# The first layer's attention of a four-layer decoder: heads on 32-row tiles, two at a time in pairs of banks, in place of keys spread over zero blocks

## The chip, the cores and the metric

The kernel runs on all eight cores of one Trainium2 chip. Time is device microseconds of the slowest core, from one launch. A core has five engines with queues of their own: TensorE (PE), VectorE (DVE), ScalarE (ACT), GpSimd (POOL) and SyncE (SP, which here only issues transfers). They meet through semaphores.

## What is computed

Four decoder blocks, one after the other, on x of shape 2 x 512 x 128. Each has causal or full self-attention, cross-attention to a short context and a feed-forward part. The change touches the first block's self-attention: 16 heads of 8 channels over 512 tokens, causal.

```python
h = _layernorm(x, ln1_w, ln1_b)
qkv = (h @ qkv_w + qkv_b).reshape(B, T, 3, H, HD)
attn = jnp.einsum('bhtd,bhsd->bhts', q, k) * scale
attn = jnp.where(causal[None, None], neg, attn)
attn = jax.nn.softmax(attn, axis=-1)
sa = jnp.einsum('bhts,bhsd->bhtd', attn, v).transpose(0, 2, 1, 3).reshape(B, T, C)
```

## The kernel before

Each core takes one batch item, and four cores share one; three of the four blocks are worked on in full by every core, and the last block on the core's own 128 tokens. Nothing crosses between cores.

The first attention goes by groups u = 0 to 3 of four heads (G0 = 4). One projection gives the keys of a group as 128 rows, 32 for each head: the 8 channels three times over, as parts cut so that reduced-precision matmuls (fp32r) keep their accuracy, and rows for the token mask and the row maximum. ScalarE writes a cut copy (k_high0) and a turned, scaled one (k_turned0), and VectorE joins the two (k_part, L1027). Queries go the same way (q_high0, q_turned0, q_part).

A score matmul must see one head's 32 rows alone. The kernel before gets this with zero blocks: KZ holds, for each group of a ring of three (RING) and each head, a 128-row block in which only that head's rows are not zero. GpSimd and VectorE zero KZ at the start (L632, L1402). For group 0 VectorE writes the four blocks itself (first_keys, L1034); for the others SP spreads the joined keys with four DMAs (spread_keys, L436), and TensorE waits for them at the first round of a group (kz_done, in row_max0, L1488). Every matmul of scores and of maxima then uses all 128 rows of the array.

Two kinds of products follow. The **rounds** (row_max0, MAXIMA0) give unscaled scores of query tile t against keys 0 to t, plus a diagonal matmul that adds the causal mask; VectorE reduces each round to row maxima (maxima0). Eleven rounds a group: tile 0 for all heads in one bank, tile 1 for two heads at a time, tiles 2 and 3 for one head at a time. Four banks are used in turn, and a round waits for the reduction three rounds back. The maxima are transposed (turn_max0) and added to the queries (build_maxima0, into QM). The **steps** k = 0 to 5 (scores0, SCORES0) give the scores of key tile s, keys on partitions: tiles 0 and 1 in two steps of two heads, tiles 2 and 3 in one step of four. ScalarE takes the exponentials (exps0, L694), GpSimd zeroes the upper triangle (zero_diagonal), and TensorE weights the values (weighted0: 32 output rows a head, four heads side by side). Scores use banks S0 and S0+1 only, so step k+1 waits for the exponentials of step k, except in the last group, which has M0 and M0+1 in turn.

The order on TensorE is written out by hand (L2121 to L2177). In step k of group u stand the scores, then rounds of group u+1 (ROUNDS_AT), the projections of group u+2, and the weighted values of group u-1 (WEIGHTED_AT). Ahead of the loop: k_proj0(0), q_proj0(0), values0, seven idle matmuls (idle_ones, which keep TensorE active), the rounds of group 0 with the projections of group 1 between, turn_max0(0). values0 (L1550) waits for four transfers of weights (w0_loaded), which SP issues once x and the first query weights have landed. VectorE's order (L1402 to L1446) answers to it. It begins with the norm, the conversion of the token mask (L1409, which k_proj0(0) waits for) and two bf16 copies.

In the later layers row_max, turn_max (L1653) and build_maxima (L1242) do the like for pairs of heads of 64 channels; there the two heads of a pair stand on rows 0 to 63 and 64 to 127 and write two banks.

## Time and profile before

| | us |
|---|---|
| three timed runs | 486.85, 485.2, 486.83 (median 486.83) |
| the profiled execution | 488.97 |
| span of its slowest core, core 3 | 487.2 |
| spans of the other seven | 478.7 to 481.8 |
| TensorE busy on core 3 | 445.6 (91%) |
| VectorE, ScalarE, GpSimd busy | 308.3, 242.2, 224.7 |

A span runs from a core's first instruction to its last; the execution's time has something around it. A row in order of time gives the start, the duration of the group of like instructions, the engine, the line, output and inputs, how many (x4), and in brackets the idle time before and who ended it. For a matmul the stationary operand's rows and columns stand first (128*128), then the moving operand's. Durations of matmuls overlap: the distance between two starts is what one costs.

### The profile page before, as it was taken

The numbers are of one execution on the slowest core, as the hardware profiler recorded it, in microseconds if no ns is written. First come the engines' busy times: TensorE is split into PE (matmuls) and PEld (weight loads), VectorE is DVE, ScalarE is ACT, GpSimd is POOL, SyncE is SP. The second block draws the span as 40 slices with busy tenths as digits, with TensorE's granted clock in tenths as the row PEclk, the third lists the DMA queues.
The fourth block names the chain that finished last, engine by engine and source line by source line (L and its number), as shares of the span: only waits on it lengthen the run. The fifth ranks groups of instructions, "written<-read, shape, count | busy, mean of one in ns | idle before, by whom it ended". The sixth has DMA issues, their size and how long they took to land.

```text
span 487.2 us, 7557 instructions; the slowest of 8 cores (478.7 to 487.2 us)
## 1 busy us (share of the span) xinstructions
PE 445.6 (91%) x2846; PEld 287.5 (59%) x2846; DVE 308.3 (63%) x687; ACT 242.2 (50%) x406; POOL 224.7 (46%) x215
## 2 busy tenths in 40 slices
PE   6679999998899999999899899999999899999777
PEld 5445564687655444553578654444553578877655
DVE  5667763564777777752775877777752775777632
ACT  2326665254455566653154455566653154466622
POOL 5531335432155778888232255778888232100000
PEclk9598999989899999999999999999999999999999
DMA  2332720200440000002200340000000000200000
GB/s 48 124 97 52 185 92 1 87 0 17 145 143 0 1 0 2 2 0 88 80 8 2 92 141 1 0 1 1 1 0 2 1 0 2 66 0 2 1 0 7
DMA packets 11015, 18.20 MB, mean 37 GB/s; under 512 B 1379, under 2 KB 9284, under 8 KB 10308
## 3 DMA queue, kind: packets, MB, share of 16 engines
q1 hardware_dynamic: 10400, 17.46, 12.1%
q8 instruction: 23, 0.38, 0.3%
q10 hardware_dynamic: 548, 0.26, 0.2%
q14 instruction: 12, 0.10, 0.1%
q0 software_dynamic: 32, 0.00, 0.0%
HBM read 16.87 MB, written 0.07 MB: 35 GB/s over the span
## 4 chain that ended last, share of the span: by engine, by line
PE 64%; DVE 17%; ACT 6%; POOL 5%; issue 4%; DMA 3%; SPq 0%; ACTq 0%; DVEq 0%; POOLq 0%
PE ps L1691 10%; PE ps L1672 7%; PE ps L1649 3%; DVE mcol L1240 2%; PE ps L1711 2%; PE ps L1526 2%; PE ps L1576 2%; PE ps L1903 2%; POOL Psum L598 2%; PE ps L1885 2%; PE ps L1927 2%; PE ps L1464 2%; PE ps L2031 2%; PE ps L2017 2%; PE ps L1499 2%
## 5 line engine op out<-in xcount | busy, mean ns | idle before, releaser
L840 ACT ACTIVATE room<-ps 128x1024 f32<-128x1024 f32 x64 | 65.6, 1025 | 64.9 <-PE ps L1678 33.3
L1240 DVE TENSOR_REDUCE mcol<-ps 128x2 f32<-128x1024 f32 x64 | 77.7, 1222 | 28.1 <-PE ps L1649 27.3
L497 POOL TENSOR_TENSOR rstd<-veps,mhalf 128x2 f32<-128x2 f32 (+1 forms) x22 | 15.3, 694 | 122.5 <-DVE veps L1015 122.3
L598 POOL TENSOR_TENSOR Psum<-Psum,room 128x1024 f32<-128x1024 f32 x28 | 66.7, 2381 | 2.0
L1691 PE MATMUL ps<-room,V 128*64 128x512 f32 x256 | 62.4, 606 | 0.0
L594 POOL TENSOR_TENSOR Psum<-room 128x1024 f32<-128x1024 f32 x16 | 38.1, 2382 | 38.8 <-PE ps L1711 19.5
L1672 PE MATMUL ps<-QK,KD 64*128 64x512 f32 x192 | 34.0, 431 | 1.6 <-ACT room L840 1.3
L1672 PE MATMUL ps<-QK 64*128 64x512 f32 x192 | 34.5, 409 | 0.9 <-ACT Um L753 0.9
L1464 PE MATMUL ps<-ones_r 128*128 128x512 f32 x106 | 32.0, 441 | 1.1 <-POOL ones_r L481 1.1
L1691 PEld LDWEIGHTS ps<-room,V 128*64 128x64 f32 x256 | 15.3, 136 | 28.5 <-issue 25.5
L1649 PE MATMUL ps<-QK 64*128 64x512 f32 x128 | 27.9, 437 | 4.2 <-DVE QM L1244 2.5
L707 ACT ACTIVATE room<-ps 128x1024 f32<-128x1024 f32 (+2 forms) x24 | 21.1, 882 | 19.4 <-PE ps L1526 19.4
L1251 DVE STREAM_TRANSPOSE O_l<-ps 128x256 f32<-128x256 f32 x16 | 7.2, 450 | 31.0 <-PE ps L1711 31.0
L1672 PEld LDWEIGHTS ps<-QK 64*128 64x128 f32 x192 | 16.9, 184 | 15.4 <-issue 11.4
L1464 PEld LDWEIGHTS ps<-ones_r 128*128 128x128 f32 x106 | 20.7, 205 | 6.7 <-issue 2.0
L611 POOL TENSOR_TENSOR room<-O_l,spread 128x512 f32<-128x512 f32 x14 | 18.0, 1286 | 13.0 <-DVE spread L1267 6.5
L1672 PEld LDWEIGHTS ps<-QK,KD 64*128 64x128 f32 x192 | 15.3, 185 | 13.8 <-ACT room L840 9.3
L1649 PEld LDWEIGHTS ps<-QK 64*128 64x128 f32 x128 | 12.3, 183 | 16.0 <-issue 14.3
L1499 PE MATMUL ps<-QK,QX0s 128*128 128x128 f32 (+3 forms) x64 | 18.7, 385 | 2.4 <-DMA QK<-hTl 2.4
L517 POOL TENSOR_TENSOR pool_pad<-mhalf 128x1 f32<-128x1 f32 x16 | 3.2, 200 | 38.4 <-ACT room L707 38.4
L603 POOL TENSOR_TENSOR QK<-K_step,KD 128x384 fp32r<-128x384 f32 x16 | 16.1, 1008 | 9.0 <-ACT KD L825 9.0
L571 POOL TENSOR_TENSOR late<-late,crec 128x512 f32<-128x512 f32 x12 | 12.3, 1046 | 14.8 <-DVE crec L1133 14.8
(271 smaller groups left out, 1013.1 us busy)
## 6 DMA issues: line engine op xcount, KB each, us to landing
wraw<-in_w_attn SPq DMA_DIRECT2D x3, 1024.0 KB, 6.2
wx<-in_w_cross SPq DMA_DIRECT2D x3, 1024.0 KB, 8.8
wc<-in_w_ctx SPq DMA_DIRECT2D x3, 768.0 KB, 5.8
wf<-in_w_ff SPq DMA_DIRECT2D x3, 768.0 KB, 6.1
wvo_even<-in_w_attn SPq DMA_DIRECT2D x2, 1024.0 KB, 6.9
room<-in_w_attn SPq DMA_DIRECT2D x1, 1024.0 KB, 6.1
wf<-in_w SPq DMA_DIRECT2D x1, 768.0 KB, 5.6
QK<-hTl SPq DMA_DIRECT2D x12, 64.0 KB, 2.0
```

The source lines that it names most:

```text
L594: pool.tensor_tensor(Psum[:, :, :], Pt[:, c % 2, 0, :, :], Pt[:, c % 2, 1, :, :], ALU.add)\
L598: pool.tensor_tensor(Psum[:, :, :], Psum[:, :, :], Pt[:, c % 2, s, :, :], ALU.add)\
L603: pool.tensor_tensor(QK[:, c % RING, KLO, 128:T], K_step[:, c % 2, :], KD[:, c % 2, :].bitcast(f32), ALU.subtract).then_inc(kd_lo, 1)
L611: pool.tensor_tensor(On[:, c % PAIRS, :], Osb, spread[:, :], ALU.mult).then_inc(o_norm, 1)
L707: act.activation(dst, src, ACT.Exp, scale=SCALE0).then_inc(s0_exp, 1)
L840: act.activation(Pt[:, c % 2, s, :, :], ps[:, S0:S0 + 2, :], ACT.Exp, scale=SCALE).then_inc(s_exp, 1)
L1240: dve.tensor_reduce(mcol[:, :, t], ps[:, bank:bank + 2, :], X, ALU.max, negate=True).then_inc(d_max, 1)
L1464: pe.matmul(ps[:, bank, :].rearrange("p (n r) -> p n r", n=TB), ones_r[:, :], ones_r[:, :].unsqueeze(1).to_broadcast([128, TB, 128]), star ...
L1499: pe.matmul(ps[:, bank, n * w:n * w + w], QX0[u % 2][:, t * 128:w], KZ[:, u % RING, j, 0:w], start=n == 0, stop=False, skip_group_check=True)
L1649: mm = pe.matmul(ps[:, row_max_bank(c, t) + e, :], q[own, QHI, t * 128:(t + 1) * 128], q[own, KHI, :], start=True, stop=True)
L1672: mm = pe.matmul(ps[:, S0 + e, :], k_part[own, :], q[own, q_part, :], start=n + s == 0, stop=n == 2 and s > 0, skip_group_check=True)
L1691: mm = pe.matmul(ps[own, O_BANK, :], V[:, c % 2, s, own], Pt[:, c % 2, s, e, :], start=s == 0, stop=s == TB - 1)
```

## The change

Keys are no longer spread. KX0 holds the joined keys, one block a group, and each matmul of scores or rounds takes the 32 rows of its head from keys and queries alone (head_rows), so that heads use different row groups of the array. They go two at a time, each into its own bank of a pair. MAXIMA0 becomes eight rounds (tile t, two lower or two upper heads), each with two diagonal matmuls, in two bank pairs: a round waits for the reduction two rounds back. VectorE reduces two banks at once. Steps 4 and 5, with four heads in two banks, put other work between their lower and upper heads, and the upper ones wait for the lower (s0_lower): transposes of maxima or a round in group 0, weighted values in groups 1 and 2, the transposes of the sums in group 3. The zero blocks, their memsets, spread_keys and its DMAs go. SP's loads of later weights wait for k0_done. Vpad's memset moves ahead of the norm. The first queries' cut copy moves from ScalarE to VectorE. Two rounds go ahead of values0, with twelve idle matmuls in front. In the later layers the turned maxima go into bank F1.

```diff
-MAXIMA0 = ((0, ALL), (1, LOWER), (1, UPPER), *((2, (j,)) for j in range(G0)), *((3, (j,)) for j in range(G0)))
+MAXIMA0 = tuple((t, heads) for t in range(TB) for heads in (LOWER, UPPER))
-KEYS_AT = 4
+KEYS_AT = 5
-ROUNDS_AT = ((1, 2, 3), (4, 5, 6), (7, 8), (9, 10), (), (11,))
-WEIGHTED_AT = (((), (), (0,), (1,), (2, 3), ()), ((), (0, 1), (2, 3), (), (), ()))
+ROUNDS_AT = ((1, 2, 3), (4, 5), (6,), (7,), (), (8,))
+WEIGHTED_AT = (((), (), (0,), (1,), (), ()), ((), (0, 1), (2, 3), (), (), ()))
...
-        KZ = QK
-        XH, KX0 = hTh[:, :], hTl[:, :]
+        KX0 = [QK[:, u, 0, :] for u in range(RING)]
+        XH = hTh[:, :]
...
-            return ((M0, M0 + 1, S0, S0 + 1) if r < ROUNDS0 else (M0, M0 + 1, F0, F1))[r % 4]
+            return (M0, S0 if r < ROUNDS0 else F0)[r % 2]
...
+        def head_rows(j):
+            return slice(32 * j, 32 * j + 32)
...
-            def spread_keys(u):
-
-                sp.wait_ge(k0_done, u + 1)
-                sp.wait_ge(zeroed_kz, 1)
-                if u >= RING:
-                    sp.wait_ge(s0_exp, step0(u - RING + 1, 0))
-                for j in range(G0):
-                    own = slice(32 * j, 32 * j + 32)
-                    sp.dma_start(KZ[own, u % RING, j, :].bitcast(f32), KX0[own, :].bitcast(f32)).then_inc(kz_done, 16)
-
-            for u in range(1, NG):
-                spread_keys(u)
-                if u == 1:
-                    qk_weights(0)
-                if u == 2:
-                    vectors(0)
-                    vectors(1)
-                    vo_weights(0)
+            sp.wait_ge(k0_done, 2)
+            qk_weights(0)
+            sp.wait_ge(k0_done, 3)
+            vectors(0)
+            vectors(1)
+            vo_weights(0)
+            sp.wait_ge(k0_done, 4)
...
+            pool.memset(Vpad[:, :, :, :], 0.0).then_inc(zeroed_v, 1)
...
+                shifts(1)
...
-            pool.memset(Vpad[:, :, :, :], 0.0).then_inc(zeroed_v, 1)
-            for u in range(1, RING):
-                pool.memset(KZ[:, u, :, :].bitcast(f32), 0.0).then_inc(zeroed_kz, 1)
             values0()
-            shifts(1)
...
-                if u >= 1:
-                    act.wait_ge(k0_done, u + 1)
-                high, bank = (XH_first, S0) if u == 0 else (XH, X_BANK)
-                act.activation(high, ps[:, bank, :], ACT.Identity, bias=wqk[:, u, 256:257])
+                act.wait_ge(k0_done, u + 1)
+                act.activation(XH, ps[:, X_BANK, :], ACT.Identity, bias=wqk[:, u, 256:257])
...
             def q_turned0(u):
                 turned, bank = (Xt_first, S0) if u == 0 else (Xt, X_BANK)
+                if u == 0:
+                    act.wait_ge(q0_ready, 1)
+                    act.wait_ge(first_query_hi, 1)
                 act.activation(turned, ps[:, bank, :], ACT.Identity, bias=qk_shift[:, u, 0:1], scale=tQ).then_inc(q0_hi, 1)
...
-                if s == 3:
-                    src = ps[:, bank, :]
+                if len(heads) == 2:
+                    dst = dst.rearrange("p (e q) -> p e q", e=2)
+                    src = ps[:, bank:bank + 2, 0:n]
                 else:
-                    dst = dst.rearrange("p (e q) -> p e q", e=2)
-                    src = ps[:, bank:bank + 2, 0:n if s < 2 else T]
+                    dst = dst.rearrange("p (m e q) -> p m e q", m=2, e=2)
+                    src = ps[:, bank:bank + 2, 0:2 * n].rearrange("p e (m q) -> p m e q", m=2)
                 act.activation(dst, src, ACT.Exp, scale=SCALE0).then_inc(s0_exp, 1)
...
-            q_high0(0)
...
-                if u >= 2:
-                    dve.wait_ge(kz_done, 64 * (u - 1))
-                dve.scalar_tensor_tensor(out=KX0, in0=XH.bitcast(f32), scalar=sK, in1=Xt,
+                if u >= RING:
+                    dve.wait_ge(s0_ready, step0(u - RING + 1, 0))
+                dve.scalar_tensor_tensor(out=KX0[u % RING], in0=XH.bitcast(f32), scalar=sK, in1=Xt,
                                          op0=ALU.mult, op1=ALU.add).then_inc(k0_done, 1)
-
...
-            def first_keys():
-
-                dve.wait_ge(k0_hi, 1)
...
-                w, n = (t + 1) * 128, len(heads)
+                bank = maxima_bank(r)
                 dst = mcol0_heads[r // ROUNDS0 % 2][:, t, heads[0]:heads[-1] + 1, ROW_MAX]
-                src = ps[:, maxima_bank(r), 0:n * w].rearrange("p (j w) -> p j w", w=w)
+                src = ps[:, bank:bank + 2, 0:(t + 1) * 128]
                 dve.tensor_reduce(dst, src, X, ALU.max, negate=True).then_inc(d0_max, 1)
...
-                                  ps[0:D + TB, M0, 0:128].unsqueeze(1).to_broadcast([D + TB, TB, 128]),
+                                  ps[0:D + TB, F1, 0:128].unsqueeze(1).to_broadcast([D + TB, TB, 128]),
...
-            dve.memset(KZ[:, 0, :, :].bitcast(f32), 0.0).then_inc(zeroed_kz, 1)
...
+            dve.tensor_copy(ident_bf[:, :], ident).then_inc(bf_done, 1)
+            dve.tensor_copy(tri_bf[:, :], tri).then_inc(bf_done, 1)
             dve.wait_ge(masks_loaded, 32)
             dve.tensor_scalar(tmr, tm8, -BIG, None, ALU.mult).then_inc(masks_done, 1)
             dve.wait_ge(keep_loaded, 16)
             dve.tensor_scalar(keep[:, :], km8[:, :], -1.0, 1.0, ALU.mult, ALU.add).then_inc(keep_done, 1)
-            dve.tensor_copy(ident_bf[:, :], ident).then_inc(bf_done, 1)
-            dve.tensor_copy(tri_bf[:, :], tri).then_inc(bf_done, 1)
-            first_keys()
+            dve.wait_ge(q0_ready, 1)
+            dve.tensor_scalar(XH_first, ps[:, S0, :], wqk[:, 0, 256:257], None, ALU.add).then_inc(first_query_hi, 1)
+            k_part(0)
+            dve.wait_ge(first_query_hi, 1)
             first_queries()
...
-                    if u >= 1:
-                        pe.wait_ge(kz_done, 64 * u)
-                if maxima_free(r) > 0:
-                    pe.wait_ge(d0_max, maxima_free(r))
-                w, bank = (t + 1) * 128, maxima_bank(r)
+                    pe.wait_ge(k0_done, u + 1)
+                if r >= 2:
+                    pe.wait_ge(d0_max, r - 1)
+                bank, w = maxima_bank(r), (t + 1) * 128
                 for n, j in enumerate(heads):
-                    pe.matmul(ps[:, bank, n * w:n * w + w], QX0[u % 2][:, t * 128:w], KZ[:, u % RING, j, 0:w],
-                              start=n == 0, stop=False, skip_group_check=True)
-                n = len(heads)
-                diagonal = ps[:, bank, 0:n * w].rearrange("p (n w) -> p n w", w=w)[:, :, t * 128:w]
-                pe.matmul(diagonal, ident_bf[:, :], tri_bf[:, :].unsqueeze(1).to_broadcast([128, n, 128]),
-                          start=False, stop=True, skip_group_check=True).then_inc(d0_ready, 1)
+                    own = head_rows(j)
+                    pe.matmul(ps[:, bank + n, 0:w], QX0[u % 2][own, t * 128:w], KX0[u % RING][own, 0:w],
+                              start=True, stop=False, skip_group_check=True)
+                for n in range(2):
+                    mm = pe.matmul(ps[:, bank + n, t * 128:w], ident_bf[:, :], tri_bf[:, :], start=False, stop=True,
+                                   skip_group_check=True)
+                mm.then_inc(d0_ready, 1)
...
-            def scores0(u, k):
+            def scores0(u, k, between=None):
...
-                per_bank = (1, 1, 2, 4)[s]
                 for m, j in enumerate(heads):
-                    bank, at = scores_bank0(u, k) + m // per_bank, m % per_bank * n
-                    mm = pe.matmul(ps[:, bank, at:at + n], KZ[:, u % RING, j, s * 128:(s + 1) * 128],
-                                   QM[:, u % 2, s * 128:T], start=True, stop=True)
+                    own = head_rows(j)
+                    if m == 2 and between is not None:
+                        mm.then_inc(s0_lower, 1)
+                        between()
+                        pe.wait_ge(s0_lower, 2 * u + k - 3)
+                    bank, at = scores_bank0(u, k) + m % 2, m // 2 * n
+                    mm = pe.matmul(ps[:, bank, at:at + n], KX0[u % RING][own, s * 128:(s + 1) * 128],
+                                   QM[own, u % 2, s * 128:T], start=True, stop=True)
                 mm.then_inc(s0_ready, 1)
...
-                pe.transpose(ps[0:D + TB, M0, 0:128], mcol[:, :, :].rearrange("p e r -> p (e r)")[:, 0:D + TB], ident)\
+                pe.transpose(ps[0:D + TB, F1, 0:128], mcol[:, :, :].rearrange("p e r -> p (e r)")[:, 0:D + TB], ident)\
...
-            values0()
-            idle_ones(M0 + 1, 7)
+            idle_ones(M0 + 1, 12)
             pe.wait_ge(bf_done, 2)
             for m in range(0, 2):
                 row_max0(m)
+            values0()
+            for m in range(2, 4):
+                row_max0(m)
             k_proj0(1)
-            for m in range(2, 6):
+            for m in range(4, 6):
...
-                    scores0(u, k)
                     early_rounds = 2 if k == 1 else 1
+                    if k == 4 and u == 0:
+                        scores0(u, k, lambda: turn_max0(1))
+                    elif k == 4 and u < NG - 1:
+                        scores0(u, k, lambda: weighted0(u - 1, 2))
+                        turn_max0(u + 1)
+                    elif k == 4:
+                        scores0(u, k, lambda: turn_sums0(u - 1))
+                    elif k == 5 and u < NG - 1:
+                        if u == 0:
+                            scores0(u, k, lambda: row_max0(rounds[0]))
+                            rounds = []
+                        else:
+                            scores0(u, k, lambda: weighted0(u - 1, 3))
+                    elif k == 5:
+                        scores0(u, k, lambda: None)
+                    else:
+                        scores0(u, k)
...
-                    if k == 4 and u + 1 < NG:
-                        turn_max0(u + 1)
...
-                    if k == 3 and u == NG - 1:
-                        turn_sums0(u - 1)
```

## Rows read from the trace of the kernel before

**Rows 1.** The table of cores: us from first to last instruction, granted clock

```profile
core 3: 487.2 us, clock 0.979
core 7: 479.9 us, clock 0.989
```

**Rows 2.** Core 3 by stretches: length, each engine's busy us, clock, DMA share, GB/s

```profile
59.70:70.90 11.20, 10.84 (x85) 6.82 (x84) 7.67 (x17) 7.23 (x10) 3.46 (x9) 1.00 0.40 125
36.30:39.70 3.40, 3.40 (x12) 2.35 (x11) 1.61 (x4) 1.02 (x1) 0.00 (x0) 0.50 0.19 65
```

**Rows 3.** Core 3 in order of time: start, us, engine, line, [idle before]

```profile
10.21 5.63 DVE L1409 TENSOR_SCALAR K_step<-K_step 1x512 bf16<-1x512 uint8 x1 [2.57 <-DMA em<-in_enc_mask]
10.29 1.80 POOL L630 MEMSET room<- 128x2048 f32 x1
...
18.39 0.22 POOL L529 TENSOR_TENSOR room<-keep 128x16 f32<-128x16 f32 x1 [2.82 <-DMA Gm<-in_wk]
...
36.06 0.85 PE L1499 MATMUL ps<-QK,QX0s 128*128 128x128 f32 x4 [2.42 <-DMA QK<-hTl]
...
36.81 1.41 PE L1526 MATMUL ps<-QM,QK 128*128 128x512 f32 x2
...
85.59 1.02 PE L1566 MATMUL ps<-late,wf 128*128 128x512 f32 x2
```

**Rows 4.** Core 7 in order of time, TensorE

```profile
16.98 2.08 PE L1553 MATMUL ps<-wf,hT 128*128 128x128 f32 x8 [4.91 <-DMA Gm<-in_wk]
...
32.82 0.73 PE L1526 MATMUL ps<-QM,QK 128*128 128x512 f32 x2
...
44.24 0.70 PE L1526 MATMUL ps<-QM,QK 128*128 128x512 f32 x2
...
80.11 1.02 PE L1566 MATMUL ps<-late,wf 128*128 128x512 f32 x2
```

**Rows 5.** Core 4 in order of time, TensorE at full clock

```profile
15.45 1.05 PE L1553 MATMUL ps<-wf,hT 128*128 128x128 f32 x8
...
16.71 1.87 PE L1464 MATMUL ps<-ones_r 128*128 128x512 f32 x7
```

**Rows 6.** Core 3 in a later layer, TensorE: pairs of 64-row tiles (64*128)

```profile
151.07 0.62 PE L1672 MATMUL ps<-QK,KD 64*128 64x512 f32 x4
151.54 0.39 PE L1672 MATMUL ps<-QK 64*128 64x512 f32 x2
151.86 0.50 PE L1576 MATMUL ps<-hTh,Wh 128*128 128x512 f32 x1
152.21 0.39 PE L1577 MATMUL ps<-hTh,Wl 128*128 128x512 f32 x1
152.44 0.40 PE L1580 MATMUL ps<-hTl,Wh 128*128 128x512 f32 x1
```

**Rows 7.** VectorE by line and shape, core 3: busy us, mean ns, idle before

```profile
L1062 DVE TENSOR_REDUCE spread<-ps 128x1 f32<-128x512 f32 x4 | 2.6, 686 | 0.3 <-PE ps L1503 0.3
L1051 DVE SCALAR_TENSOR_TENSOR QX0s<-hTh,cst,O_l 128x512 fp32r<-128x512 f32 x1 | 0.8, 753 | 0.0
L1240 DVE TENSOR_REDUCE mcol<-ps 128x2 f32<-128x1024 f32 x64 | 77.7, 1222 | 28.1 <-PE ps L1649 27.3
```

**Rows 8.** Core 3 in order of time, steps 3 to 5

```profile
68.91 0.23 PE L1503 MATMUL ps<-tri_bf,ident_bf 128*128 128x128 bf16 x1
...
69.27 0.23 PE L1503 MATMUL ps<-tri_bf,ident_bf 128*128 128x128 bf16 x1
...
70.21 0.74 PE L1526 MATMUL ps<-QM,QK 128*128 128x256 f32 x4
...
70.99 1.03 ACT L707 ACTIVATE room<-ps 128x1024 f32<-128x1024 f32 x1 [0.79 <-PE ps L1526]
71.32 0.86 PE L1538 MATMUL ps<-room 128*32 128x256 f32 x16
...
72.11 0.66 PE L1526 MATMUL ps<-QM,QK 128*128 128x128 f32 x4
```

More of the change, by code:

```diff
@@ L1028, in k_part @@
                 dve.wait_ge(k0_hi, u + 1)
-                if u >= 2:
-                    dve.wait_ge(kz_done, 64 * (u - 1))
-                dve.scalar_tensor_tensor(out=KX0, in0=XH.bitcast(f32), scalar=sK, in1=Xt,
+                if u >= RING:
+                    dve.wait_ge(s0_ready, step0(u - RING + 1, 0))
+                dve.scalar_tensor_tensor(out=KX0[u % RING], in0=XH.bitcast(f32), scalar=sK, in1=Xt,
                                          op0=ALU.mult, op1=ALU.add).then_inc(k0_done, 1)
-            def first_keys():
-                dve.wait_ge(k0_hi, 1)
-                dve.wait_ge(zeroed_kz, 1)
-                for j in range(G0):
-                    own = slice(32 * j, 32 * j + 32)
-                    ins = dve.scalar_tensor_tensor(out=KZ[own, 0, j, :], in0=XH[own, :].bitcast(f32), scalar=sK[own, :],
-                                                   in1=Xt[own, :], op0=ALU.mult, op1=ALU.add)
-                ins.then_inc(k0_done, 1)
             def first_queries():
@@ L1442, in _ @@
                         outputs0(u - 2)
-                    if k == 3 and u == NG - 1:
+                    if k == 4 and u == NG - 1:
                         outputs0(u - 1)
@@ L2170, in _ @@
                             weighted0(u - 1, s)
-                    if k == 3 and u == NG - 1:
-                        turn_sums0(u - 1)
                     if u == NG - 1 and k == 5:
```

8 lines of the change are left out of this document (4 added, 4 removed).

## The prediction

> **What bounds the kernel now.** I read the table of cores first. Core 3 ends last, 487.2 us, and most cores end near 480, as core 7 does [rows 1]. So the time is that of one late core, and the question is where it is late. The execution took 488.97 us, 1.77 more than core 3's span; the three timed runs have a median of 486.83, 2.14 below it. All sums below are made on the profiled execution and moved by these two numbers at the end.
>
> The table by stretches gives one full group of the first attention (59.7 to 70.9): TensorE is busy 10.84 of 11.20 us at full clock, VectorE 7.67, ScalarE 7.23 [rows 2]. In the loop TensorE is the bound, with a chain beside it: scores of a step, exponentials, scores of the next step in the same banks.
>
> The start is another matter. On core 3 VectorE's 512-byte mask conversion took 5.63 us, from 10.21, exactly while GpSimd ran its memsets [rows 3]. The keys of group 0 then took four 32-row operations, and the keys of group 1, spread by DMA, held TensorE for 2.42 us more. Scores began at 36.81 [rows 3]. On core 7 nothing of that shows, yet its scores began at 32.82 [rows 4]: TensorE stood 4.91 us for the weights of the values (landed 16.98), ran the values at half clock, then seven idle matmuls, and only then the maxima. VectorE's eleven reductions follow.
>
> **The start after the change.** The zero blocks, their three memsets and the four DMAs a group are gone, so the conversion is free, and the first keys are one operation. For group 0, VectorE copies the first query part (0.7, as any 512-column pass out of PSUM here, [rows 7]), ScalarE takes the turned part, VectorE joins keys and queries (0.75 each): some 2.4 us behind the query projection, which the twelve idle matmuls (0.24 each, [rows 5]) cover. Rounds 0 and 1 now stand ahead of the values, so they run while the weights are on their way. The values still wait for those weights, and everything behind them on TensorE's queue too. That landing is the new start: 18.39 on core 3, 16.98 on core 7. It is issued behind x and the first query weights, which the change doesn't touch.
>
> From the landing: values 1.26 us at full clock, as on core 4 [rows 5]; rounds 2 and 3 (0.56 each, priced below) and the key projection (1.2), 2.3; round 4's matmuls, 0.6; arrival 0.2 (a 512-column matmul shows 0.39 where the next starts after 0.23, [rows 6]). Meanwhile ScalarE has cut the keys of group 1 (two passes of 0.7 behind the projection), and VectorE runs round 4 (0.96), the key part (0.75), rounds 5 (0.96), 6 and 7 (1.22 each). Round 4's reduction starts 3.2 behind the values, waits 0 to 0.1 for the keys, and the last ends at 8.3. Transposes with arrival 0.7 and the addition 0.7 follow: scores at 9.8 with the waits between behind the values, 11.1 behind the landing. The moved key cut adds no wait: its place after round 4 is where ScalarE delivers. For core 3: 18.4 + 11.1 = 29.5 instead of 36.81, **7.3 us less**. For core 7: 28.1 instead of 32.82, 4.7 less.
>
> Core 3 also lost time to the clock. After the 2.42 us stand the granted clock was 0.50 from 36.3 to 39.7 [rows 2]. Its loop (36.81 to the fold of queries at 85.59, [rows 3]) took 48.8 us, core 7's 47.3 (32.82 to 80.11, [rows 4]). That DMA wait is gone: **1.5 less**. The new stand, from the end of round 1 to 18.4, is 1.8 us by estimate (conversion done at 10.6, projections 2.4, queries 2.4, two rounds 1.2); if it costs the clock as that of 2.42 did, values and first rounds pay 1.3 to 3 us. I take zero and keep 3 for the range.
>
> **The loop.** What a pair of tiles costs stands in the later layers, where 64-row pairs write two banks: two pairs of 512 columns start 0.47 us apart (151.07 to 151.54), so a pair costs 0.235, as much as one full matmul (152.21 to 152.44). Two heads cost one [rows 6]. For 32 rows I take the same, 0.235 for 512 columns and in proportion below. Not shown here are 32-row tiles of the kind; the bounds are 0.235 and 0.47 a pair.
>
> A change of tile shape costs, too. From the last 64-row pair to the full matmul is 0.32 instead of 0.235, and that one is followed at 0.35 instead of 0.23 (151.54, 151.86, 152.21, 152.44): 0.20 in all. I take 0.20 for a switch either way, with 0 and twice that as bounds. The diagonals stay full 128x128 matmuls, so every round goes into the small shape and out of it. Counted over a group (scores and a first round share a stay): 19 switches in group 0, none before; 24 in groups 1 and 2, 6 before; 5 more than before in group 3. That is 60 more.
>
> The Trainium skill (TensorEngine Tiling, Tiling Modes) says that changing the mode, not just the tile, drains TensorE; it speaks against exactly this interleaving. The trace agrees, at 0.20 us. [...]
>
> TensorE's work for group 1: switches +3.6 (18 x 0.20); pairs of scores and of maxima, 5120 columns each in half the stream, -1.15 twice; loads hidden no more behind a short diagonal went (a t=3 head takes 0.36 against 0.23 + 0.06, [rows 8]), -1.2 over eleven rounds; five more diagonals of 0.07, +0.35. Sum +0.4 of work. VectorE's reductions are 6.6 instead of 7.0 a group, off the path there.
>
> Steps 4 and 5 get longer. Step 4 runs now from 70.21 to 72.11, 1.90, scores, exponentials 1.03 from 70.99, next scores, with transposes and sixteen weighted matmuls (0.86) inside that time [rows 8]. After the change half of those stand between the lower and upper heads: 0.32 + 0.2 + 0.43 + 0.32, arrival 0.2, exponentials 1.03: 2.4, while TensorE's own work in it is 1.9 (with switches and transposes). Step 5 likewise takes 1.6 with 1.35 of work. So it idles 0.75 there, against 0.36 in the whole group now [rows 2]: +0.4, in all +0.8. That counts a load both as hidden behind no diagonal before and as part of a switch after; with those taken once per round it is +0.2. I take **+0.5 each** for groups 1 and 2. Group 3 has no maxima; its scores are shorter and its exponentials the bound: **-0.4**.
>
> Group 0 has a new wait. In its step 4 the transposes of the maxima stand between lower and upper heads, so the exponentials wait for VectorE's last reduction. VectorE can start round 2 of the next group 2.5 us into the group (behind the key projection), and has 0.69 x 2, key part 0.75, 0.96 x 2, 1.22 x 2, query part 0.75: 7.2, so it ends at 9.75 (512 columns 0.69, 1024 1.22; 768 and 256 lie on the line through them, [rows 7]). TensorE is at step 4 at 8.1. Upper heads at 10.4, exponentials to 11.7, step 5 until 13.1. Before, this group took 11.42 (32.82 to 44.24, [rows 4]), with its scores ahead of the transposes. **+1.7.**
>
> Edits at nothing: the turned maxima of the later layers go to bank F1 instead of M0, but row_max still waits for m_built, so no wait falls. SP's weight loads move from the key spreading to k0_done, some us earlier, into room nobody needs. The Vpad memset (1.80, [rows 3]) now runs beside the first statistics, ahead of GpSimd's rstd; it can hold the norm by a part of that length, which the weights' landing hides; bounds 0 and 1.8.
>
> **Sum.** The loop gives 1.7 + 0.5 + 0.5 - 0.4 = +2.3. Core 3: 487.2 - 7.3 - 1.5 + 2.3 = 480.7. Core 7: 479.9 - 4.7 + 2.3 = 477.5, so core 3 stays last. Plus 1.77 around it is 482.5 for the profiled execution; the median lies 2.14 below: **480.3 us**.
>
> **Rivals.** (a) *The switches are free or hidden*: in their steps TensorE would have waited for exponentials anyway, and group 0's VectorE wait stays. Loop -3 to -4 from the forecast: 476. For it: steps 4 and 5 have room; against: TensorE is busy 97% of the group [rows 2]. (b) *The stand behind round 1 costs the clock*, and values, projections and early rounds run at half: 483, with a late landing on some core 485. For: the 2.42 us stand did. Against: this one is a quarter shorter, and ends in dense work. (c) *The other side*: a switch of 32-row tiles is dearer than one of 64-row tiles. It sits in every round of the loop, 60 times. The time is 480.3 + 60 x (p - 0.20); it passes the old median from p = 0.31 and 489.3 (0.5% slower) from p = 0.35. With p = 0.40 it is 492. If pairs also ran one after the other, 14 pairs a group in three groups and 6 in the last, at 0.17 on average, would add 8. For: more row groups must finish; against: a drain is a wait for the last column, and the 64-row rows bound it at 0.21. (d) *The spread of cores was only chance*: if the timed runs' slowest core is late by its landing, not by the memsets, only core 7's 2.4 net comes off: 484.4.
>
> **Numbers.** Forecast with its own spread 478 to 483: 0.50. (a) 0.17, (b) 0.13, (d) 0.10, (c) 0.10, of which 0.07 above 489.3. The range 475 to 486 leaves out (c) and part of (a). What a measurement can tell from no change is about 0.5%, 2.4 us: faster is below 484.4: 0.50 + 0.17 + most of (b) and half of (d), 0.79; same 0.14; slower 0.07.
>
> **What would show it.** Right: mask conversion 0.4 us and no QK<-hTl DMA; values held only by the weights' DMA; scores 11 us behind it; pairs starting within 0.01 us; row-maximum rounds 0.6 to 0.8 us apart; group 0 near 13 us with upper scores released by VectorE; step 4 near 2.4. Wrong: scores later than 31 us on every core, rounds at over 1 us, or a group over 14.

## The result and the profile after

The changed kernel takes 501.86 us by the median of its runs, the kernel before 486.01 beside it: a ratio of 1.0323, 95% interval 1.0295 to 1.035. It is 3% slower where 480.3 was forecast, and outside the range. One of the changed kernel's four executions, at 539.1 us, had the cores of one die at a lower clock than the others; it counts in the median and not in the ratio.

The profiled execution took 503.52 us. The table of cores, span and granted clock, beside [rows 1]:

```profile
core 0: 497.9 us, clock 0.938
...
core 3: 491.6 us, clock 0.948
...
core 5: 486.2 us, clock 0.965
core 6: 501.8 us, clock 0.922
```

The clock, not one late core, stands out: 0.92 to 0.965, where before it was 0.979 and 0.989. Core 0 by stretches (length, then busy us of TensorE, its loads, VectorE, ScalarE and GpSimd, granted clock, DMA share, GB/s), from the first scores to the fold of queries:

```profile
28.14:37.30 9.16, 7.33 (x43) 3.26 (x43) 7.80 (x12) 6.10 (x8) 1.55 (x4) 1.00 0.47 55
37.30:42.39 5.09, 3.03 (x14) 1.94 (x15) 2.62 (x12) 1.62 (x2) 0.84 (x3) 0.50 0.95 237
42.39:62.46 20.07, 19.54 (x89) 7.24 (x90) 8.41 (x11) 8.59 (x12) 5.11 (x11) 0.50 0.31 99
62.46:79.53 17.07, 16.20 (x84) 6.77 (x85) 7.61 (x14) 7.30 (x11) 4.49 (x11) 0.50 0.00 0
79.53:85.10 5.57, 5.57 (x18) 1.76 (x22) 1.90 (x7) 2.39 (x3) 2.15 (x5) 0.50 0.01 3
85.10:93.61 8.51, 7.96 (x84) 3.79 (x77) 1.74 (x7) 4.22 (x6) 4.95 (x11) 1.00 0.00 0
```

From 37.3 to 85.1, 47.8 us on end, TensorE ran at the lower of its two clock levels, 1.2 GHz. Groups 1 and 2 are the third and fourth row: 20.07 and 17.07 us. TensorE is the bound still in them, busy 19.54 of 20.07. The kernel before on this core, its whole loop and then the same two groups:

```profile
31.30:78.61 47.31, 44.82 (x313) 25.61 (x312) 29.82 (x70) 30.39 (x40) 18.96 (x41) 1.00 0.39 100
42.72:55.31 12.59, 12.49 (x84) 7.09 (x85) 8.52 (x16) 8.59 (x12) 5.12 (x11) 1.00 0.83 204
55.31:66.56 11.25, 10.21 (x78) 6.35 (x79) 7.60 (x17) 7.23 (x11) 4.42 (x11) 1.00 0.19 72
```

The whole loop takes 65.5 us in place of 47.3. The loads of later weights that run beside the fall (DMA share 0.95) don't explain it: before, group 1 had a share of 0.83 at full clock. Other cores look alike: the clock was low for 44 to 48 us inside the loop on cores 1, 2, 3 and 7, 31 on core 5, 59 on cores 4 and 6.

The start went as forecast. Core 0 in order of time, beside [rows 3]:

```profile
9.43 0.41 DVE L1390 TENSOR_SCALAR K_step<-K_step 1x512 bf16<-1x512 uint8 x1 [1.63 <-DMA em<-in_enc_mask]
...
15.40 0.33 PE L1481 MATMUL ps<-QK,QX0s 32*128 32x128 f32 x2
...
16.42 1.16 PE L1539 MATMUL ps<-wf,hT 128*128 128x128 f32 x8
...
28.14 0.49 PE L1512 MATMUL ps<-QM,QK 32*128 32x512 f32 x2
```

The mask conversion is 0.41, no transfer of keys holds a round, and the scores come 11.7 us behind the landing of the values' weights, where the values start (forecast 11.1). They started at 26.8 to 28.5 on seven cores, where before it was 30.5 to 36.8. Steps 4 and 5 of group 0 on TensorE, with the new wait for VectorE (0.84):

```profile
36.23 0.38 PE L1512 MATMUL ps<-QM,QK 32*128 32x256 f32 x2 [0.48 <-ACT room L698]
37.45 1.11 PE L1495 MATMUL ps<-cst,O_l 128*128 128x128 f32 x4 [0.84 <-DVE O_l L1042]
38.49 0.58 PE L1512 MATMUL ps<-QM,QK 32*128 32x256 f32 x2
40.19 0.47 PE L1512 MATMUL ps<-QM,QK 32*128 32x128 f32 x2 [1.12 <-ACT room L698]
```

That wait is one of several. From the start of step 2 to the last scores of step 5, TensorE was busy for 4.74 of 7.84 us, and the clock fell inside this stretch:

```profile
33.30:41.14 7.84, 4.74 (x29) 2.68 (x28) 6.15 (x15) 3.78 (x5) 1.55 (x4) 0.76 0.85 111
```

Core 5 had its clock back from 49.9 to 60.1. Its steps 4 and 5 of group 1 there, beside [rows 8], are what the change costs at full clock:

```profile
53.32 0.38 PE L1512 MATMUL ps<-QM,QK 32*128 32x256 f32 x2
53.63 0.64 PE L1524 MATMUL ps<-room 128*32 128x256 f32 x8
54.20 0.38 PE L1512 MATMUL ps<-QM,QK 32*128 32x256 f32 x2
54.51 0.66 PE L1495 MATMUL ps<-cst,spread 128*128 128x128 f32 x4
55.70 0.33 PE L1512 MATMUL ps<-QM,QK 32*128 32x128 f32 x2 [0.53 <-ACT room L698]
...
57.42 0.50 PE L1512 MATMUL ps<-QM,QK 32*128 32x512 f32 x2 [0.56 <-ACT room L698]
```

Step 4 took 2.38 us and step 5 1.72, forecast 2.4 and 1.6. On the slowest core, 6, the low clock began earlier, behind a stand of 1.12 us for the values' weights, and stayed:

```profile
17.11 1.88 PE L1539 MATMUL ps<-wf,hT 128*128 128x128 f32 x8 [1.12 <-DMA Gm<-in_wk]
```
```profile
17.30:33.66 16.36, 16.30 (x56) 8.86 (x56) 7.60 (x10) 4.21 (x10) 6.52 (x20) 0.50 0.21 65
33.66:92.40 58.74, 54.34 (x238) 21.65 (x238) 27.23 (x52) 25.20 (x33) 14.08 (x30) 0.50 0.20 57
```

### The profile page after: what moved, and what is told of

Its sections match the earlier page's. It is cut to its first block, busy times and chain, and to the rows that moved or that the text cites. A ratio compares the mean times of both kernels' runs of the same rounds, so it can differ in the third digit from the quotient of the medians.

```text
span 501.8 us, 7574 instructions; the slowest of 8 cores (486.2 to 501.8 us)
## 1 busy us (share of the span) xinstructions
PE 466.1 (93%) x2871; PEld 287.1 (57%) x2871; DVE 300.7 (60%) x672; ACT 241.5 (48%) x405; POOL 220.8 (44%) x213
## 4 chain that ended last, share of the span: by engine, by line
PE 66%; DVE 15%; ACT 6%; POOL 5%; issue 4%; DMA 3%; SPq 0%; DVEq 0%; POOLq 0%; ACTq 0%
PE ps L1677 10%; PE ps L1658 7%; PE ps L1635 3%; PE ps L1512 3%; PE ps L1524 2%; DVE mcol L1220 2%; PE ps L1697 2%; PE ps L1562 2%; PE ps L1913 2%; PE ps L1481 2%; PE ps L1446 2%; PE ps L1889 2%; POOL Psum L591 2%; PE ps L1484 2%; PE ps L1871 2%
## 5 line engine op out<-in xcount | busy, mean ns | idle before, releaser
L1446 PE MATMUL ps<-ones_r 128*128 128x512 f32 x111 | 35.3, 461 | 1.1 <-POOL ones_r L472 1.1
L1446 PEld LDWEIGHTS ps<-ones_r 128*128 128x128 f32 x111 | 22.8, 215 | 7.8 <-issue 2.5
L1042 DVE TENSOR_REDUCE spread<-ps 128x2 f32<-128x256 f32 (+3 forms) x16 | 13.0, 823 | 18.0 <-PE ps L1484 17.7
L1512 PE MATMUL ps<-QM,QK 32*128 32x512 f32 (+3 forms) x64 | 18.2, 582 | 3.7 <-ACT room L698 3.5
L1512 PEld LDWEIGHTS ps<-QM,QK 32*128 32x128 f32 x64 | 8.4, 260 | 21.7 <-issue 17.1
```

Source lines behind the costliest of these rows:

```text
L1446: pe.matmul(ps[:, bank, :].rearrange("p (n r) -> p n r", n=TB), ones_r[:, :], ones_r[:, :].unsqueeze(1).to_broadcast([128, TB, 128]), star ...
L1512: mm = pe.matmul(ps[:, bank, at:at + n], KX0[u % RING][own, s * 128:(s + 1) * 128], QM[own, u % 2, s * 128:T], start=True, stop=True)
```

## The experiments

Three theories: (A) narrow tiles are what the low clock comes with; (B) it is the drains, TensorE's pauses at a change of tile shape; (C) the new stand, the wait for VectorE in step 4 of group 0, starts it. All runs below but the probe are ratios to the kernel before on the same chip.

**Same schedule, more rows** (of the changed kernel; each score is the sum of two heads' with 64 rows, of four with 128).

```diff
-            return slice(32 * j, 32 * j + 32)
+            return slice(64 * (j % 2), 64 * (j % 2) + 64)
```

> Edit: head_rows gives 64 rows (the lower half for heads 0 and 2, the upper for 1 and 3) in place of 32, in the rounds and in the scores, so that a pair still uses two different row groups, and queues, waits, switches of tile shape and instruction counts are the same. Each score is then the sum of two heads' (not the reference's). The changed kernel's first attention ran at a granted clock of 0.50 for about 48 us on most cores and took 64 to 68 us instead of 47. Theory A (the tiles use few rows of the array, and the low clock follows from that): the clock is 1.00 again in the loop, the loop is near 49 us, the whole 480 to 486 us. Theory B (the drains between tile shapes leave TensorE waiting too often): nothing changes in them, the clock stays 0.50, 500 us. Theory C (one wait in group 0, for VectorE's last reduction ahead of the transposes, starts it): 500 us as well.

Measured: 489.31 us, 1.0103 (1.0056 to 1.0151). Nothing but the rows differs, and by the two ratios the time fell by about 11 us; it still lies 3 us above what A forecast and 11 under B and C. In the loop the clock was low for 13.7 us on three cores and 17 to 27 on the others. Core 2, its low stretch in groups 0 and 1, then all of group 2 and group 3:

```profile
38.00:51.70 13.70, 11.83 (x42) 5.14 (x43) 5.81 (x13) 6.01 (x8) 4.34 (x8) 0.50 0.47 138
58.58:70.19 11.61, 10.15 (x85) 4.82 (x85) 7.19 (x14) 7.23 (x11) 4.50 (x11) 1.00 0.00 1
70.19:81.75 11.56, 11.03 (x97) 4.96 (x98) 3.63 (x14) 6.62 (x9) 7.08 (x15) 1.00 0.01 1
```

With all 128 rows (`slice(0, 128)`):

> Edit: head_rows gives all 128 rows, so no tile shape changes, and the two heads of a pair run one after the other (each score is the sum of four heads', not the reference's). Theory A: clock 1.00 in the loop; by the rows of before a group loses its switches (up to 3.6 us) and pays 2.3 us for pairs that no longer overlap, so the whole is 479 to 485 us. Theory B: the same clock, 479 to 485 us, as the drains are gone too; only together with the 64-row kernel does it tell A from B. Theory C: the wait in group 0 is left, so the clock falls there and the whole is near 500 us.

Measured: 489.86 us, 1.0101 (1.0071 to 1.0131); the clock was low for 3.4 us on four cores, up to 10.2 on the others. Core 0, the end of group 0, the low stretch, and group 2:

```profile
31.00:39.60 8.60, 5.29 (x31) 3.62 (x30) 6.94 (x16) 4.49 (x6) 2.16 (x7) 1.00 0.59 170
39.60:43.00 3.40, 3.40 (x9) 1.67 (x9) 0.43 (x1) 1.02 (x1) 2.60 (x4) 0.50 0.01 2
55.26:68.11 12.85, 11.21 (x84) 6.76 (x85) 7.46 (x14) 7.22 (x11) 4.50 (x11) 1.00 0.00 1
```

More rows, less low clock: 31 to 59 us in the loop at 32 rows, 14 to 27 at 64, 3 to 10 at 128 (where the switches are gone as well). C fell as the whole cause: the same thin end of group 0, TensorE busy for 5.29 of 8.60 us, is followed here by 3.4 us of low clock. The time is 5 us above what A and B forecast and 10 under C, though: group 2 took 12.85 us at full clock, 1.6 over before, with no narrow tile in it. Most of that (1.2) is steps 4 and 5, whose split order is the change's and whose pairs run one after the other here. So the clock isn't all that this kernel lost.

**The stand in group 0 taken away.**

```diff
-                        scores0(u, k, lambda: turn_max0(1))
+                        scores0(u, k, lambda: None)
+                        turn_max0(1)
```

> Edit: in step 4 of group 0 the transposes of the maxima stand behind the upper heads' scores again and not between lower and upper heads, so that the exponentials of this step don't wait for VectorE's last reduction. The stand of 0.8 to 1.1 us on TensorE near 36.6 and 39.1 us in the changed kernel goes from step 4. Theory C: the clock stays 1.00, the loop is near 49 us and the whole 481 to 486 us. Theories A and B: the clock falls to 0.50 near the same place or a few us later; up to 1.5 us less from the step itself, 499 to 503 us.

Measured: 498.56 us, 1.0251 (1.02 to 1.0302). The stand is 0.36 us and group 0 12.56 on core 0 in place of 14.25, but from 35.6 on the clock is low for 44.4 us all the same:

```profile
35.60:80.00 44.40, 41.86 (x195) 16.70 (x193) 19.67 (x41) 18.89 (x25) 12.62 (x27) 0.50 0.25 69
```

C is out for this stand; the other waits of group 0 are left (TensorE busy for 2.44 of 3.63 us just ahead of the fall). At 64 rows the same edit (again the sum of two heads'):

> The changed kernel with 64 rows in place of 32 (each score the sum of two heads') and with the transposes of the maxima behind the upper heads' scores in step 4 of group 0, so that TensorE doesn't stand 0.8 to 1.1 us there. With 64 rows alone the clock was low for 13.7 us from 37 us on on most cores, 489.3 us. Theory: with 64 rows the fall hangs on that stand; without it the clock stays 1.00, group 0 takes 12.1 to 12.5 us and group 1 12 to 13 us in place of 17.3: the loop 48 us, 479 to 483 us. Rival: the narrow work alone lowers it at 64 rows too: low for 10 us or more in groups 0 and 1, 486 to 490 us.

Measured: 489.17 us, 1.0071 (1.0039 to 1.0102). The clock was low for 10 to 27 us in the loop: the rival held, and the stand matters little at 64 rows too.

**More dense work.** In each round, ahead of its matmuls:

```diff
+                idle_ones(bank, 1)
```

> Edit: at the head of each round of the first attention, one more full matmul of ones (128 rows, 128 columns, 512 moving columns) into the round's own bank, which the round then overwrites: 32 more full-array matmuls, the result unchanged. At full clock one is 0.235 us, at half 0.47. Theories A and B both allow that added dense work brings the clock back: loop 49 + up to 7.5, the whole 484 to 490 us. If it doesn't bring it back, the additions cost up to 15 us: 508 to 516 us. Theory C: the wait in group 0 is still there, so the clock falls at it as before: 508 us or more.

Measured: 516.5 us, 1.0647 (1.0585 to 1.0709); the clock was low for 51 to 61 us. The 32 more full matmuls didn't bring it back, and on core 0 a round grew by 0.9 us at half clock (group 1: 27.26 against 20.07, eight rounds).

**The probe**: the kernel before with blocks of matmuls of ones ahead of everything, on TensorE alone.

```diff
...
+            for _ in range(64):
+                rows(0, 32, M0)
+                rows(32, 32, M0 + 1)
+            for _ in range(60):
+                full(O_BANK)
...
+            for _ in range(32):
+                rows(0, 32, M0)
+                rows(32, 32, M0 + 1)
+                full(X_BANK)
...
```

> The kernel before, with blocks of matmuls of ones (512 moving columns each) in front of everything, on TensorE alone: 80 full ones; 64 pairs of 64-row tiles in two banks; 64 pairs of 32-row tiles; 64 single 32-row tiles; 64 fours of 32-row tiles in four banks; 32 times a 32-row pair and a full one in turn; 32 times a 64-row pair and a full one in turn; 60 full ones behind each. Theory A (narrow tiles are what the low clock comes with): it falls to 0.50 inside the blocks of single 32-row tiles and of 32-row pairs, not in those of fours and of 64-row pairs, and comes back in the full ones. Theory B (the drains between shapes): it stays 1.00 in every block of one shape, and falls in the two mixed blocks, in which a turn takes more than 0.47 us. If neither falls, what lowered it in the loop is something that only stands there. At full clock a pair should cost 0.235 us, and a turn of the mixed blocks 0.47 plus two switches (0.40 in all by the prediction).

Core 0, TensorE in order of time (the blocks, and the first turns of the mixed ones):

```profile
20.79 14.82 PE L2126 MATMUL ps<-ones_r 64*128 64x512 f32 x128
...
49.39 14.82 PE L2126 MATMUL ps<-ones_r 32*128 32x512 f32 x128
...
77.96 23.72 PE L2126 MATMUL ps<-ones_r 32*128 32x512 f32 x64
...
117.72 14.82 PE L2126 MATMUL ps<-ones_r 32*128 32x512 f32 x256
...
146.29 0.50 PE L2126 MATMUL ps<-ones_r 32*128 32x512 f32 x2
146.72 0.49 PE L2122 MATMUL ps<-ones_r 128*128 128x512 f32 x1
147.14 0.50 PE L2126 MATMUL ps<-ones_r 32*128 32x512 f32 x2
...
204.66 0.51 PE L2122 MATMUL ps<-ones_r 128*128 128x512 f32 x1
205.10 0.50 PE L2126 MATMUL ps<-ones_r 64*128 64x512 f32 x2
205.53 0.49 PE L2122 MATMUL ps<-ones_r 128*128 128x512 f32 x1
```

and the stretches that tell the clock, of the single tiles and of the two mixed blocks:

```profile
82.60:104.90 22.30, 22.30 (x53) 16.78 (x53) 0.00 (x0) 0.00 (x0) 0.00 (x0) 0.50 0.00 0
...
150.80:186.00 35.20, 35.20 (x75) 13.88 (x73) 0.00 (x0) 0.00 (x0) 0.00 (x0) 0.50 0.00 0
205.10:232.50 27.40, 27.40 (x97) 12.18 (x97) 0.00 (x0) 0.00 (x0) 0.00 (x0) 1.00 0.00 1
```

Dense, 64 pairs of 64 rows, 64 pairs of 32 rows and 64 fours of 32 rows all take 14.8 us, 0.23 each, at full clock. So a pair costs what one head costs, and so would four. Single 32-row tiles (23.72 us for 64) lost the clock 4.6 us into the block, and on every core. A 32-row pair in turn with a full matmul lost it too, here after 4.5 us and on every core at some point of the block; a 64-row pair in turn with a full one kept it on all eight. Such a turn takes 0.85 to 0.87 us where its two parts cost 0.46: 0.20 a switch, for 32 and for 64 rows. Neither A nor B alone fits: dense narrow pairs keep the clock, drains between wide tiles keep it, and narrow pairs with drains between lose it. TensorE counts as busy in every one of these rows.

**One part of the change at a time, in the kernel before.** Scores of steps 0 to 3 on 32 rows:

```diff
-                    mm = pe.matmul(ps[:, bank, at:at + n], KZ[:, u % RING, j, s * 128:(s + 1) * 128],
-                                   QM[:, u % 2, s * 128:T], start=True, stop=True)
+                    own = slice(32 * j, 32 * j + 32) if s < 2 else slice(0, 128)
+                    mm = pe.matmul(ps[:, bank, at:at + n], KZ[own, u % RING, j, s * 128:(s + 1) * 128],
+                                   QM[own, u % 2, s * 128:T], start=True, stop=True)
```

> The kernel before, with one part of the change alone: in steps 0 to 3 of a group the scores take the 32 rows of their head, from the same zero blocks, each head into its own bank, as before; the result unchanged. Rounds, diagonals, order and start are those of before. 16 pairs less half their columns: at full clock a group's scores cost some 0.8 us less in TensorE's stream and 4 to 8 switches of up to 0.2 us more. Theory A: 3584 of a group's 10240 score and maxima columns are narrow now (in half the time), so the clock is low in a part of the loop: 488 to 495 us. Theory B: few drains (8 in a group against 24), so the clock stays 1.00 and the whole is within 2 us of before.

Measured: 484.66 us, 0.9982 (0.9957 to 1.0006), with the clock at 1.00 through the loop on seven of eight cores: what B forecast, and not what A did. Group 3 on core 0:

```profile
67.99:79.55 11.56, 11.07 (x97) 5.25 (x98) 3.64 (x14) 6.61 (x9) 6.99 (x16) 1.00 0.01 1
```

That is 0.49 us less than before; group 1 took 0.27 more. The rounds of tiles 2 and 3 on 32 rows, one head each (the same `own` in row_max0 for t >= 2):

> The kernel before, with the other part alone: the eight rounds of tiles 2 and 3, one head each, take 32 rows; no pairs (each has its own bank and a full diagonal behind it), so nothing overlaps; 16 switches of shape in a group, the result unchanged. Theory A: single 32-row tiles, 3584 of 10240 columns, in their full time: low clock in most of the loop, 492 to 500 us. Theory B: 16 drains a group where the changed kernel has 24: low clock as well, 492 to 500 us. At full clock: up to 16 x 0.2 us a group less what the weight loads hid before, 0 to 8 us in all, 486 to 494 us. With the kernel whose scores alone are narrow it says which part carries the fall.

Measured: 496.22 us, 1.0217 (1.0197 to 1.0236). The time is in the range that both theories gave, but the clock was low for only 6.8 us of the loop, and more than half of the cost is at full clock. Two rounds of tile 2 of core 0, and below them, core 6 ahead of the fall of its clock and behind it:

```profile
68.76 0.44 PE L1500 MATMUL ps<-QK,QX0s 32*128 32x384 f32 x1
69.13 0.23 PE L1504 MATMUL ps<-tri_bf,ident_bf 128*128 128x128 bf16 x1
69.29 0.44 PE L1500 MATMUL ps<-QK,QX0s 32*128 32x384 f32 x1
```
```profile
60.18:66.50 6.32, 6.32 (x32) 3.71 (x36) 5.38 (x14) 4.13 (x6) 1.49 (x4) 1.00 0.01 3
66.50:73.30 6.80, 6.80 (x28) 2.86 (x21) 1.82 (x3) 1.45 (x3) 1.47 (x3) 0.50 0.00 0
```

It is 0.53 us from round to round, where before two such rounds started 0.30 apart. Group 2 took 12.78 us for 11.25 on core 0. On core 6 TensorE was busy for all of the 6.3 us ahead of the fall, so here it took no stand at all. Both parts together:

> The kernel before with both narrow parts (scores of steps 0 to 3, and rounds of tiles 2 and 3 one head at a time), everything else as before. Alone the scores left the clock at 1.00 (same time as before), and the rounds had 7 us of low clock and 2.2% more. If the parts only add up: 494 to 497 us, low clock for 7 us. If together they cross a point, as the changed kernel seems to: low for 30 us or more, loop over 60 us, 500 us or more. If the changed kernel's order, its stands in group 0 or its pairs in rounds are what is needed, it adds up only.

Measured: 503.83 us, 1.0397 (1.0328 to 1.0467), more than the sum of the two (-0.2% and 2.2%). The clock was low for 14 to 34 us of the loop. So it takes neither the change's start nor its pairs in the rounds nor the thin end of its group 0: narrow work in the order of before loses the clock too, if for a shorter time.

**Fewer switches, even narrower.** In the changed kernel the diagonals on 32 rows too (three quarters of the causal mask are left out of the maxima):

```diff
-                    mm = pe.matmul(ps[:, bank + n, t * 128:w], ident_bf[:, :], tri_bf[:, :], start=False, stop=True,
+                    own = head_rows(heads[n])
+                    mm = pe.matmul(ps[:, bank + n, t * 128:w], ident_bf[own, :], tri_bf[own, :], start=False, stop=True,
```

> The changed kernel, with each diagonal matmul on the 32 rows of its head too (three quarters of the causal mask are left out of the maxima), so that a round no longer changes the tile shape within itself: up to 16 of its 24 switches a group go, the narrow pairs stay, and even more of the work is narrow. The block probe kept the clock at 1.00 in dense pairs of 32 rows and in 64-row pairs in turn with full matmuls, and lost it in single 32-row tiles and in 32-row pairs in turn with full matmuls. Theory D (narrow tiles and drains together lower the clock; dense narrow pairs don't): low clock on a clearly shorter stretch than the 48 us of the changed kernel, loop 50 to 58 us, 484 to 493 us. Theory A (narrow alone): low for 48 us or more; at half clock with fewer switches 496 to 502 us.

Measured: 496.13 us, 1.0234 (1.0198 to 1.027), at the low end of what A forecast; the clock was low for 41 to 56 us of the loop. The switches within the rounds cost about a microsecond a group at half clock (16.09 for 17.07 in group 2); they aren't what holds the clock down. Theory D, narrow tiles and drains together, forecast a clearly shorter stretch and fell in that form. But this edit narrows work as well as it removes drains, so it doesn't tell what drains alone add.

**The start by itself.** In the kernel before, rounds 0 to 2 ahead of the values:

```diff
-            values0()
-            idle_ones(M0 + 1, 7)
+            idle_ones(M0 + 1, 12)
             pe.wait_ge(bf_done, 2)
-            for m in range(0, 2):
+            for m in range(0, 3):
                 row_max0(m)
+            values0()
             k_proj0(1)
-            for m in range(2, 6):
+            for m in range(3, 6):
...
```

> The kernel before, with the change's order at the start alone: twelve idle matmuls and rounds 0 to 2 of group 0 ahead of the values, in place of the values and seven idle matmuls ahead of them; zero blocks, spreading by DMA, 128 rows, everything else as before. By the prediction's reckoning of the start the scores come some 11 us behind the landing of the values' weights, 28 to 29 us in place of 31 to 33, without the fall of the clock: 3 us less on most cores, 482 to 484 us by the median. If the gain of the start hung on the joined keys and the freed memsets instead, it would be within 1 us of before.

Measured: 489.81 us, 1.0072 (1.0051 to 1.0093), slower by 0.7% where 3 us less was forecast. Core 0, VectorE and GpSimd:

```profile
7.83 5.51 DVE L1023 TENSOR_SCALAR xhat<-x,mv,rstd 128x128 f32<-128x128 f32 x2 [0.34 <-POOL rstd L497]
```
```profile
7.90 1.79 POOL L630 MEMSET room<- 128x2048 f32 x1
9.64 3.54 POOL L632 MEMSET QK<- 128x2048 f32 x2
```

Half of a norm, elsewhere 0.60 us, ended when the third memset did. On five of the eight cores the norm or the mask conversion was held like this, on three in the profile of before (cores 3, 4 and 5); with the small copies behind them it is seven and six. The Trainium skill (SBUF — State Buffer, "SBUF: two separate sides") has VectorE, in some of its operations, and GpSimd share a pair of ports as an exclusive lock; the row agrees, and shows the wait lasting over three memsets in a row. Next the memsets' place alone: Vpad's early, and those of the zero blocks behind VectorE's last copy, with the key spreading waiting for them:

```diff
-                sp.wait_ge(zeroed_kz, 1)
+                sp.wait_ge(zeroed_kz, 3)
...
+            pool.memset(Vpad[:, :, :, :], 0.0).then_inc(zeroed_v, 1)
...
-            pool.memset(Vpad[:, :, :, :], 0.0).then_inc(zeroed_v, 1)
+            pool.wait_ge(bf_done, 2)
             for u in range(1, RING):
                 pool.memset(KZ[:, u, :, :].bitcast(f32), 0.0).then_inc(zeroed_kz, 1)
```

> The kernel before, with the memsets' new place alone (Vpad's ahead of the norm, those of the zero blocks behind VectorE's bf16 copies); values still ahead of the rounds. In the kernel before and in those built on it the norm or the mask conversion took 5.2 to 5.6 us on most cores beside the memsets. Theory: the memsets are what held the start, and the order of rounds and values then gives the 1.5 to 2.5 us that the values and their wait take: scores at 30.5 to 31.5 us on every core, 482.5 to 484.5 us. Rival 1: the memsets are all of it, the same 481.8 us as the kernel with both. Rival 2: on most cores the values wait for their weights anyway, which hides the memsets' cost, and the time is that of before, 485 us.

Measured: 483.73 us, 0.9967 (0.9943 to 0.9991). None of these VectorE operations is held on any core, and the scores start at 27.2 to 31.7. The time is as the theory had it; the scores started up to 3.3 us earlier on some cores and spread more. And the two together, with fourteen idle matmuls:

> The kernel before with its own loop, and three things at the start: rounds 0 to 2 of group 0 ahead of the values (as in the kernel with the order alone, with fourteen idle matmuls), Vpad's memset ahead of the norm as in the change, and the memsets of the zero blocks on GpSimd only behind VectorE's bf16 copies, so that norm and mask conversion run beside none of them. The kernel with the order alone had scores at 28.68 us on core 3, whose norm stood free, and at 37.95 us on core 0, whose second half of the norm took 5.4 us beside the memsets. Theory: with the memsets out of the way every core has scores at 28.5 to 30.5 us, and the loop is the 47.4 us of before at full clock: 480 to 483 us, 1% under before. Rival: the start is late for another reason on most cores (the load of x or of the weights), and the whole stays at 485 to 489 us.

Measured: 481.83 us, 0.9925 (0.99 to 0.995): **0.75% faster than the kernel before**, and so faster than both. The scores start at 28.8 to 31.2, and the loop takes 47.3 to 47.4 us at full clock on every core. With narrow scores in groups 0 and 3 on top:

> The kernel just described, and the scores of steps 0 to 3 on 32 rows in groups 0 and 3 alone, where the scores-only kernel took 0.1 and 0.48 us less a group than before with the clock at 1.00. Theory: 0.5 to 0.6 us less than the kernel just described, 479.5 to 482.5 us. Rival: the narrow scores lower the clock behind the new start, and it is slower than that kernel by 1.5 us or more.

Measured: 482.28 us, 0.9935 (0.9914 to 0.9956), not to be told from it. The loop is 46.7 us, 0.6 less as expected, but the scores started later in this execution.

## Why the prediction was wrong

- **The step that failed is the loop's sum**, "+2.3", whose every term was priced at full clock. The granted clock in the loop was never a term, and no rival held it for the loop. The runs showed 47.8 us of half clock in it on core 0, and +18.2. Core 0 from start to end, against before: 3.2 us less by the start, 18.2 more in the loop, 2.8 more behind the fold (404.3 for 401.5), where a low stretch of 10.2 us stands.
- **At full clock the sum was about right.** A group put together from core 5's steps is 2.21 + 1.70 (steps 0 and 1, group 2) + 1.82 + 1.60 + 2.38 + 1.72 (steps 2 to 5, group 1) = 11.43, 0.2 over before (forecast 0.5); all ran at full clock but for most of the step of 1.70. Step 4's terms in the prediction add up to 2.5, not 2.4; it took 2.38. Half clock made it 17.07, a factor of 1.49. By that factor the 47.8 low us of core 0 would be 32.0, and its loop 49.7: 2.4 over before. That is an estimate; no run shows the changed kernel's whole loop at full clock.
- **Switches**: 0.20 each, as taken; **pairs**: 0.23, two heads at the price of one, as taken. Rivals (a) and (c) are out. In the probe the rule of the Trainium skill (TensorEngine Tiling (Array Packing), Tiling Modes), that a change of mode drains TensorE, is borne out at 32 rows too.
- **Group 0's wait**: expected end at 13.1; 13.58 on core 7, where only the last steps were at half clock, and the stand for VectorE is there. **Group 3**: -0.4 forecast, -0.5 with 64 rows at full clock (11.56 for 12.05). Of the signs named for being wrong, one came: groups of over 14 us (14.25, 20.07 and 17.07 on core 0).
- **The start**: mask conversion and key transfer as said, the scores 0.6 later than summed. But the sum went by core 3, held by the memsets, with 7.3 us to win at the start. Rival (d), that its lateness was chance, is borne out: the memsets hit some cores in one execution and others in the next, and moving them took only 0.33% off, 1.6 us.
- **Rival (b)**, the stand ahead of the values costing the clock, came true on core 6, but its scores came 16.5 us behind the landing, 4.8 more than on core 0, instead of 1.3 to 3, and the clock didn't come back until 92.4. The rival priced a passing loss, as behind the 2.42 us stand of before, where the clock was low for 3.4 us and full-array work followed [rows 2].
- **How it was missed**: TensorE was busy 97% of the group [rows 2], and this was silently taken to mean that its clock is safe. The row says nothing of a loop in which 32 of a group's 84 matmuls use a quarter of the array's rows.

**Shown**: with queues, waits and counts unchanged, 32, 64 and 128 rows give 31 to 59, 14 to 27 and 3 to 10 us of low clock in the loop; the stand in step 4 of group 0 isn't the cause; narrow rounds lose the clock without any stand; scores and rounds together lose more than the sum of both. **Open**: what exactly the chip weighs. The edit that removed drains also narrowed the diagonals. The other waits at the end of group 0 were not removed. In every form of the changed kernel the clock fell there, or right behind it, on most cores; so they may set where it falls first, and the low stretches that are left at 64 and 128 rows weren't traced to one of them.

## What to carry to other kernels

Row tiles that halve the work can halve the clock too: before splitting a full-array matmul into narrow tiles, count how much of the array the stretch will use, drains included, and look at the granted clock first, not at the busy share. Price each change of tile shape (0.20 us here, so 0.40 in and out) against what the pair saves (0.23 at 512 columns): pairs pay in dense runs, not in turn with full matmuls. And if GpSimd clears buffers early, keep it off the time in which VectorE works on the critical path; that alone was worth 0.33% here, and 0.75% together with the order of the start.

## What was not expected of the hardware

TensorE busy 19.54 of 20.07 us and at half clock for 48 us on end. The Trainium skill (TensorE: Matmul & The Clock Gate, "What's actually happening") has the clock gated by how busy TensorE has lately been; the probe shows that busy in the profile's sense is not enough, as single 32-row tiles without a gap between them ran at 0.50. Adding full matmuls between them (the padded rounds) didn't help either: 51 to 61 us of low clock. Also, behind the fold a core takes 399.7 to 399.9 us with one low stretch of 3.4 us in it, 401.1 to 401.7 with two, 402.8 with three and 404.2 with four, over the cores of the kernel before and of the one with the clean start together, so that 2 us won at the start can be lost again there.
